# Attention block with routed and shared experts on one core: row maxima transposed, written and loaded earlier, with part of the key loads moved

**Profiler page.** One profiled execution on the slowest core, in us unless ns is written; L12 is line 12 of the kernel. 1 busy time (PEld: TensorE's weight loads), 2 busy tenths in 40 slices (PEclk: granted clock), 3 DMA queues, 4 the chain that ended last, 5 costly groups with the idle time before them and its releaser, 6 DMA issues.

```text
span 2405.2 us, 51756 instructions
## 1 busy us (share of the span) xinstructions
PE 2337.8 (97%) x19966; PEld 1554.8 (65%) x19966; DVE 1992.4 (83%) x3243; ACT 1712.9 (71%) x3279; POOL 1012.4 (42%) x1013
## 2 busy tenths in 40 slices
PE   7999999999999999999999998999999999999998
PEld 6874444444444444444444446999999988988898
DVE  7889999999999999999999974777777775555555
ACT  4447888888998898888988987777777763233332
POOL 2112555543224445445455323433343354445444
PEclk9999999999999999999999999999999999999999
DMA  8984544443324334334343333677777764334432
GB/s 296 379 325 157 169 146 141 157 138 107 87 84 123 118 115 124 118 116 125 114 130 117 107 94 125 229 244 239 237 238 245 238 192 125 106 105 130 134 106 88
DMA packets 189750, 383.15 MB, mean 159 GB/s; under 512 B 54164, under 2 KB 100756, under 8 KB 176292
## 3 DMA queue, kind: packets, MB, share of 16 engines
q1 hardware_dynamic: 151536, 219.17, 28.8%
q0 software_dynamic: 36880, 159.87, 20.6%
q10 hardware_dynamic: 1088, 0.79, 0.1%
HBM read 247.86 MB, written 140.31 MB: 161 GB/s over the span
## 4 chain that ended last, share of the span: by engine, by line
PE 70%; SPq 11%; DMA 8%; DVE 4%; ACT 3%; issue 2%; POOL 0%; DVEq 0%; POOLq 0%; ACTq 0%
PE ps L527 68%; SPq L1509 8%; DMA Md<-mT 6%; PE ps L540 3%; DMA OPS<-Md 2%; DVE mx L1003 2%; SPq L1515 2%; ACT pta L842 1%; ACT accs L849 1%; DVE mx L1006 1%; SPq L1540 1%; SPq L1552 1%; SPq L1528 0%; ACT qkH L822 0%; DVE qkL L993 0%
## 5 line engine op out<-in xcount | busy, mean ns | idle before, releaser
L1003 DVE TENSOR_REDUCE mx<-ps 128x1 f32<-128x512 f32 x1552 | 963.7, 677 | 36.8 <-PE ps L527 36.5
L527 PE MATMUL ps<-OPS 52*128 52x512 f32 (+1 forms) x4096 | 749.1, 448 | 35.0 <-DMA OPS<-Md 32.9
L527 PEld LDWEIGHTS ps<-OPS 54*128 54x128 f32 (+1 forms) x4096 | 351.1, 186 | 494.8 <-ACT pta L842 213.1
L842 ACT ACTIVATE pta<-ps 128x512 f32<-128x512 f32 x1024 | 541.0, 597 | 113.7 <-PE ps L527 99.1
L842 ACT ACTIVATE ptb<-ps 128x512 f32<-128x512 f32 x1024 | 536.0, 599 | 48.5 <-PE ps L527 40.1
L527 PE MATMUL ps<-OPS,WB 128*128 128x256 f32 (+2 forms) x2364 | 384.7, 315 | 3.9 <-DVE WB L1111 2.2
L527 PEld LDWEIGHTS ps<-OPS,WB 128*128 128x128 f32 (+1 forms) x2364 | 332.3, 182 | 29.2 <-issue 4.9
L527 PE MATMUL ps<-ptb,VB 128*32 128x352 f32 (+1 forms) x4096 | 304.9, 393 | 0.0
L527 PE MATMUL ps<-pta,VB 128*32 128x352 f32 (+1 forms) x4096 | 300.9, 388 | 0.1
L1006 DVE TENSOR_REDUCE mx<-ps 128x2 f32<-128x1024 f32 x248 | 300.2, 1211 | 0.9 <-PE ps L527 0.9
L1261 POOL TENSOR_SCALAR m<-m 128x16 f32<-128x16 f32 x64 | 17.0, 265 | 590.3 <-DVE m L1016 590.3
(11 more groups left out here) (171 smaller groups left out, 2867.1 us busy)
## 6 DMA issues: line engine op xcount, KB each, us to landing
OPS<-QKh SPq DMA_DIRECT2D x512, 64.0 KB
Xs<-zero POOLq DMA_DIRECT2D x71, 256.0 KB, 3.6
xr<-Xs SPq DMA_DIRECT2D x71, 256.0 KB, 5.3
Ys<-VB SPq DMA_DIRECT2D x71, 256.0 KB, 5.1
QKh<-qkH SPq DMA_DIRECT2D x16, 1024.0 KB, 6.8
QKl<-qkL SPq DMA_DIRECT2D x16, 1024.0 KB, 8.4
OPS<-QKl SPq DMA_DIRECT2D x256, 64.0 KB
asum<-Sd SPq DMA_DIRECT2D x64, 256.0 KB
```

The lines of the kernel that those rows point to most:

```text
L527: return self.e.matmul(o, l, r, start=start, stop=stop)
L842: self.e.activation(pt(m)[:, half * GT:(half + 1) * GT], ps[:, n % 3, :], ACT.Exp).then_inc(sem["exp"], 1)
L1003: self.e.reduce_max(mx[:, r % 2, hh, i, half:half + 1], ps[:, bank, :], AX.X).then_inc(sem["mxred"], 1)
```

**Starting point.**

| quantity | value |
|---|---|
| time, median of 3 runs | 2404.72 us (2400.94 to 2411.63) |
| the profiled execution: its own time | 2407.15 us |
| the profiled execution: its span | 2405.2 us |
| busy TensorE matmul / VectorE / ScalarE / GpSimd | 97% / 83% / 71% / 42% |
| chain that ended last | PE 70%, SyncE's queue 11%, DMA 8%, VectorE 4% |
| stretch 840 to 1040 us, in the attention stage | PE busy 197.98 us, VectorE 198.68, ScalarE 179.84 |

**Computes.**

```python
xn = _layernorm(x, axis=-1)
Q, K, V = ((xn @ W + b).reshape(B, S, H, Hd) for W, b in ((Wq, bq), (Wk, bk), (Wv, bv)))
scores = jnp.einsum('bqhd,bkhd->bhqk', Q, K) * scale + _alibi_bias(S, H, x.dtype)[None]
attn = jax.nn.softmax(scores, axis=-1)
out = jnp.einsum('bhqk,bkhd->bqhd', attn, V).reshape(B, S, D) @ Wo + bo
h = silu(einsum('tc,ech->eth', xf, W1)) * einsum('tc,ech->eth', xf, W2)
y = einsum('eth,ehc,te->tc', h, W3, w) + (silu(xf @ Ws1) * (xf @ Ws2)) @ Ws3
return x + out + y
```

**Modification.** The transposition of the maxima and their write move from the third double step (`kc == 4`, after the first three score and maxima matmuls) to the end of the second (`kc == 2`). Reading them back moves from the end of the fourth double step's program (`kc == 6`) to that of the second, between two parts of the operand loads. Those two parts, the loads of keys, move from the first double step to the second; the two parts that load queries stay.

```diff
@@ attention
                 else:
-                    if v == 0 and kc == 4 and r + 1 < NPAIR:
+                    if v == 2 and kc == 2 and r + 1 < NPAIR:
                         self.max_rows(r + 1)
                     if s >= 2:
                         self.values(*divmod(s - 2, 8), v)
@@ attention
             if kc == 0:
                 self.next_pair(r)
-            elif kc == 6 and r + 1 < NPAIR:
-                self.place_rows(r + 1)
+            elif kc == 2:
+                self.load_operands(r, 2)
+                if r + 1 < NPAIR:
+                    self.place_rows(r + 1)
+                self.load_operands(r, 3)
             if kc >= 4 and r >= 1:
                 self.heads(r - 1, kc // 2 - 1)
@@ next_pair
         if r >= 1:
             self.heads(r - 1, 0)
-        for i in range(4):
-            if 1 <= r and r + 3 < NPAIR:
-                self.load_pair(r + 3, i)
+        self.load_operands(r, 0)
+        self.load_operands(r, 1)
         if r >= 2:
             self.heads(r - 2, 3)
+
+    def load_operands(self, r, i):
+
+        if 1 <= r and r + 3 < NPAIR:
+            self.load_pair(r + 3, i)
```

**Effect.** New time over old: 0.9844, so faster.

| quantity | before | after |
|---|---|---|
| median time | 2407.14 us (4 runs, 2400.94 to 2411.63) | 2367.32 us (4 runs, 2364.93 to 2371.07) |
| ratio after / before | | 0.9844, 95% interval 0.9826 to 0.9861 |
| the profiled execution: its time, its span | 2407.15 us, 2405.2 us | 2366.02 us, 2364.1 us |
| PE busy in the span, span less PE busy | 2337.8 us, 67.4 us | 2329.9 us, 34.2 us |
| mean granted clock of the profiled execution | 0.992 | 0.998 |

The kernel is 1.6% faster. The medians lie 39.8 us apart and the two spans 41.1 us; 31 us were forecast.

A forecast was written before the change was run, and what follows sets the result against it. The prediction took the attention stage as bound by TensorE and VectorE, both busy almost without a gap except for waits tied to the next pair's rows. Removing 31 us of these gave 2404.7 - 31 = 2374 us, range 2365 to 2392 us.

The forecast's parts named there:

- a write that left 2.5 us after its transposition: Attention stage, one pair: transposition done at 928.9 us, write issued at 931.42, the queue still working through key loads begun at 926.34.
- The write was forecast: Attention stage, same pair: transposition moves up three reductions to about 926.9 us, without waiting; the write goes out near 927.2.
- The read was forecast: Same pair: rows asked for some 2.6 us after the write, as before (931.42 to 934.01), landing about 2.1 us later.
- its reserve of over three us: Same pair: rows land near 932 us, needed near 935.8; over three us in hand, against a longest wait of 2.3 us.
- The rival, an early transposition that waits for GpSimd: Attention stage: late negated maxima hold up VectorE about 1 us in each of 63 pairs; 2435 us; slower by over 0.5%: 0.05.
- the bound: Attention stage: gain limited by TensorE's 32.9 us idle for rows and VectorE's 33.7 us idle for TensorE; 31 us taken.
- The forecast direction: Whole kernel: faster by over 0.5%, chance 0.84; within 0.5%, 0.11; slower by over 0.5%, 0.05.

**Why the prediction was right, and where its sum fell short.**

The main cause of the measured gain: the small write of the next pair's maxima no longer stands behind the loads of keys in SyncE's in-order queue, so the rows of the query operand that are read back from it land before the scores need them, and TensorE's waits for them fell from 32.9 to 1.9 us.

- **The queue, not the transposition, holds the rows back.** The prediction read this from a write that left 2.5 us after its transposition, behind the key loads. It held, though that pair had more than the usual lag: over all 63 pairs the median is 1.5 us. With the transposition alone moved, it ended 1.8 us earlier but the write left when it had left before, and the kernel took 2406.6 us against 2405.4 before, with 38.0 us of waits. With the key loads put behind the write and the read between them, and the transposition left where it was, it took 2366.6 us with 1.0 us of waits.
- **What counts is when the rows land, and not how the loads are spread.** With the key loads behind the write but the transposition 2.9 us later than before, the kernel took 2443.2 us with 67.2 us of waits.
- **A microsecond of wait costs a microsecond of idle time.** The table takes the profiled executions between the first and the last of the copies of the accumulators that ScalarE makes at the end of each pair, where TensorE does the same 12,032 matmuls in every kernel. The idle time follows the waits for the rows to within about 2 us.

| kernel | waits for the rows, us | stretch, us | PE idle in it, us | PE busy in it, us |
|---|---|---|---|---|
| before | 32.9 | 1247.5 | 33.9 | 1213.6 |
| after | 1.9 | 1211.5 | 3.7 | 1207.8 |
| transposition alone moved | 38.0 | 1245.3 | 39.0 | 1206.3 |
| key loads behind the write, transposition in its old place | 1.0 | 1210.2 | 2.9 | 1207.3 |
| key loads behind the write, transposition late | 67.2 | 1281.4 | 67.8 | 1213.6 |
| as after, the read back in its old place | 5.8 | 1213.8 | 7.5 | 1206.3 |

- **Times within the pair.** The write was forecast 5.5 us after that copy of the accumulators; in the kernel after it left 5.7 us after it (median). The read was forecast 2.6 us behind the write, "as before", a figure of one pair, and here the prediction took for fixed what is not: over all 63 pairs the rows were asked for 2.0 to 6.0 us behind the write in the kernel before (median 3.1) and 2.0 to 6.4 us in the kernel after (median 3.5, with the issue of four key loads, about 2 us, in it). This also decides which pairs waited before: the 36 that did had 4.1 us in the mean, the other 27 had 2.4 us, while the lag of the write was nearly the same (1.7 and 1.4 us). The forecast held because its reserve of over three us covers a write that takes up to about 6.4 us, which is just the longest measured; it was not sized for that. With the read put behind all key loads and the sums' write, the kernel still took only 2369.5 us, with 5.8 us of waits. The Trainium skill ("DMA: Bandwidth & Descriptors", the section on the anatomy of one DMA, which describes transfers issued by GpSimd) puts most of a small DMA's fixed time of about 2 us down to the receipt of its last write. In one pair of the kernel before, the chain that ended last holds 2.58 us for the write and 1.79 us for the read, both issued by SyncE: of that size, but no run here shows what part the receipt has in it.
- **The rival, an early transposition that waits for GpSimd.** It was priced at 2435 us. VectorE waited for the negated maxima once in the whole stage, 1.0 us, as before. It did not happen.
- **The sum: 31 us forecast, 39.8 measured.** The step that failed is the bound, "what is won is bounded twice, by the 32.9 us of TensorE and by the 33.7 us of VectorE". It took the busy time of the matmuls as fixed. Of the 41.1 us between the two spans, 36.0 lie in the stretch of the table: 30.2 are idle time (33.9 to 3.7 us), as the bound has it, and 5.8 are busy time of the same matmuls (1213.6 to 1207.8 us). The other 5.1 us lie ahead of it and behind it, where no wait for rows is, and no run here explains them; both parts vary by several us among the kernels, in no order with the waits. The term left out is the clock that waits can cost: behind a wait of 2.09 us the granted clock averaged 0.66 over the next 10 us, and six score matmuls took 1.65 us instead of 0.96. In the profile of the kernel before this happened behind five of the 36 waits, in that of the kernel after behind none. The Trainium skill ("TensorE: Matmul & The Clock Gate", the part on the clock gate) says that the array's clock has two levels, 1.2 and 2.4 GHz, and that the lower is that of an idle array. The trace agrees in that each of those five low stretches stands behind a wait.
- **How sure the clock's share is.** The twelve runs of the three kernels with under 6 us of waits in their profiles have a mean clock of 0.998 to 1.000; thirteen runs of the kernel before have 0.992 to 0.998, ten with the transposition alone moved (38.0 us) 0.991 to 0.997, and four with the transposition late (67.2 us) 0.985 to 0.993. That the waits lower the clock is shown by this order. How much one execution loses is partly chance: in the profile with the transposition alone moved the clock fell behind only two of 36 waits, and its busy time was 1206.3 us, no more than in the kernel after. An estimate of the usual share: a straight line through the thirteen runs of the kernel before gives about 2.5 us for each 0.001 of mean clock, and the means of the thirteen (0.9946) and of the twelve (0.9983) lie 0.0037 apart, some 9 us. It is an upper estimate, since a run with a lower clock may also have waited longer. The one run of the kernel before at 0.998 took 2390.18 us, still 23 us more than the kernel after at the same clock.

The forecast direction, the queue as the cause and the range (2365 to 2392 us) held; 2374 us was 7 us too high, and the measured 2367.3 us is near the fast end of the range.

**What to carry to other kernels.**

Where one in-order queue issues both bulk loads for later work and a short dependent round trip (write, wait, read) for the next step, compare the time at which the write becomes possible with the time at which it leaves: if the queue is still issuing loads, making its input earlier gains nothing, and moving the loads behind it can gain most of the wait (here 31 of 32.9 us). Take the lag of the write and the time until it lands from all repetitions and not from one: here the rows were asked for 2.0 to 6.4 us behind the write. Part of the bulk loads can stand between the write and the read, since the queue would wait there anyway. When TensorE's waits are priced, look also at the granted clock behind the longest of them; their idle time was not an upper bound of what removing them was worth here.

**What the runs showed of the hardware that was not expected.**

The granted clock of a TensorE that is otherwise never idle fell to 1.2 GHz (a clock of 0.50 in the profile) behind single waits of 1.46 to 2.35 us: a wait of 1.46 us at 320 us of the kernel before was followed by score matmuls of 1.55 instead of 0.97 us for six, and by a clock of 0.50 from 321 to 323 us. It does not happen behind each such wait. Of the waits for rows of 1.46 us or more, five of five were followed by it in the profile of the kernel before, two of seven with the transposition alone moved, and six of twelve with the key loads behind the write and the transposition late; waits of 2.39 and 2.13 us in the second of these were followed by a clock of 1.00. No shorter wait for rows was followed by it. The mean clock varied between runs of one kernel, from 0.992 to 0.998 in thirteen runs of the kernel before, and their times with it, from 2410.29 to 2390.18 us.

The time that a tiny write to DRAM took was not constant: the queue could ask for the rows between 2.0 and 6.0 us behind the write in one and the same execution of the kernel before.
